# A cross-attention kernel whose unit of work becomes 1024 rows and half the heads, with the rounded copy of x made by VectorE

## The edit

A unit is now a pair of blocks (1024 rows, 8 tiles of 128) and half of the heads (8), so there are again 16 units, each with as many scores as a block had. Q, S and AV are done per unit, OUT per block of 512 rows as before, once both halves of the heads are there. AV's matmuls become 256 columns wide, with two groups of heads in place of four. The hi part of xT is copied by VectorE in place of ScalarE (but for the first block); the small addition of epsilon to the row sums goes from ScalarE to GpSimd, on two tiles at a time. K and Wq are prepared in halves of their columns. V is stored in DRAM in the layout in which it is used, with zeros, so that one transfer for each quarter brings it back in place of six. The last two tiles of the last block are finished by one VectorE operation each. The order of the work on every engine and in the DMA queue is written anew.

```diff
-        AT_hi = sb("AT_hi", [P, C, ROWS], FP32R)
-        QT_hi = sb("QT_hi", [P, 2, C, ROWS], FP32R)
-        E = sb("E", [P, T, H, KW], FP32)
-        TP = sb("TP", [P, NBLK, T, Q32], FP32)
+        AT_hi = sb("AT_hi", [P, 2 * T, 2, 2 * P], FP32R)
+        QT_hi = sb("QT_hi", [P, 2, 2, PAIR], FP32R)
+        E = sb("E", [P, T2, HH, KW], FP32)
+        TP = sb("TP", [P, NBLK, T2, Q32], FP32)
...
                 for kb in range(3):
                     for q in range(4):
                         part = slice(Q32 * q, Q32 * q + Q32)
                         for j in range(HG):
-                            u, par = divmod(HG * g + j, 2)
-                            last = mm(av_bank[DK * j:DK * j + DK, q, g * P:g * P + P],
-                                      Vp[part, b // BB % 2, par, kb, u, :],
-                                      TP[part, 5 * u + 2 * par + kb, :, :].rearrange("p t q -> p (t q)"),
+                            two, par = divmod(HG * gi + j, 2)
+                            last = mm(av_bank[DK * j:DK * j + DK, q, 2 * P * gi:2 * P * gi + 2 * P],
+                                      Vp[part, h, par, kb, two, :],
+                                      TP[part, 5 * two + 2 * par + kb, :, :].rearrange("p t q -> p (t q)"),
                                       start=(kb == 0), stop=(kb == 2), tile_position=(Q32 * q, DK * j))
...
-                cp(xT_hi[:, b % 2, cs, :], xT_raw[:, b % 2, cs, :], ACT.Copy).then_inc(xt_hi, 1)
+                nc.vector.tensor_copy(xT_hi[:, b % 2, cs, :], xT_raw[:, b % 2, cs, :]).then_inc(xt_hi, 1)
...
-                cp(sum_eps[:, t, :], rowsum[:, t, :], ACT.Identity, bias=sum_eps_c[:, :]).then_inc(sum_ready, 1)
+                nc.gpsimd.tensor_tensor(out=sum_eps[:, 2 * k:2 * k + 2, :].rearrange("p t h -> p (t h)"),
+                                        in0=rowsum[:, 2 * k:2 * k + 2, :].rearrange("p t h -> p (t h)"),
+                                        in1=sum_eps_c[:, :].broadcast_to((P, 2 * HH)), op=ALU.add).then_inc(sum_ready, 1)
...
+            def finish_row(b, i):
+                dve.wait_ge(centered, 4 * b + i + 1)
+                dve.wait_ge(rstd_ready, 4 * b + i + 1)
+                stt(out=Y[:, b % 2, i, :], in0=qo("OUT", b, i)[:, :], scalar=rstd[:, b % 2, i:i + 1],
+                    in1=b_row[:, :], op0=ALU.mult, op1=ALU.add).then_inc(finished, 1)
```

TensorE's order at the end, before and after:

```diff
-                elif s == 17:
-                    S(15, 2, 1), OUT(14, 0), S(15, 3, 0), S(15, 3, 1), OUT(14, 1), OUT(14, 2), OUT(14, 3)
-                elif s == 18:
-                    AV(15, 0), AV(15, 1), AV(15, 2), AV(15, 3)
-                elif s == 19:
-                    OUT(15, 0), OUT(15, 1), OUT(15, 2), OUT(15, 3)
+                elif s == 17:
+                    S(15, 3), AV(14, 1), S(15, 4), S(15, 5)
+                elif s == 18:
+                    OUT(13, 0), S(15, 6), S(15, 7)
+                elif s == 19:
+                    pass
+                elif s == 21:
+                    OUT(13, 1), OUT(13, 2), OUT(13, 3), AV(15, 0), AV(15, 1), OUT(14, 0), OUT(14, 1)
+                    OUT(14, 2), OUT(14, 3), OUT(15, 0), OUT(15, 1), OUT(15, 2), OUT(15, 3)
```

More of the change, by code:

```diff
@@ L38, with saves @@
           (1, 0, 16, 0, 16), (1, 1, 0, 16, 32), (1, 2, 0, 48, 29)]
+def saves(batch):
+    pieces = []
+    for par, kb, at, key, n in PIECES:
+        row = batch * SK + key
+        first = min(n, P - row % P)
+        pieces.append((row // P, row % P, par, kb, at, first))
+        if first < n:
+            pieces.append((row // P + 1, 0, par, kb, at + first, n - first))
+    return sorted(pieces)
+SAVES = [saves(batch) for batch in range(B)]
 def xattn_program(nc, xT, x, ctxT, mask, WqT, WkT, WvT, WoT, qk_b, bv, bo, ln_g, ln_b, out):
@@ new lines, in xattn_program, with own_finish @@
+        free_places = list(range(2 * T))
+        for u in range(NB):
+            for i in range(T):
+                AT_PLACE[u, i] = free_places.pop(0)
+            if u % 2 == 1:
+                free_places += [AT_PLACE[v, i] for i in range(T) for v in (u - 1, u)]
+        def own_finish(o, k):
+            return o == NB - 1 and k >= 2
+        QO_TURN = ((("OUT", 4, 1), ("Q", 1, 3), ("OUT", 4, 2), ("OUT", 4, 3), ("Q", 0, 0),
+                    ("Q", 0, 1), ("OUT", 3, 0), ("Q", 0, 2)),
+                   (("OUT", 4, 1), ("Q", 1, 3), ("OUT", 4, 2), ("OUT", 4, 3), ("Q", 0, 0),
+                    ("Q", 0, 1), ("OUT", 3, 0), ("Q", 0, 2), ("OUT", 3, 1)))
@@ L185, in xattn_program @@
         QO_ORDER = []
-        for s in range(-3, NB + 5):
-            turn = QO_EDGES.get(s, tuple((kind, s - lag, i) for kind, lag, i in QO_TURN))
+        for s in range(-3, NB + 6):
+            turn = QO_EDGES.get(s, tuple((kind, s - lag, i) for kind, lag, i in QO_TURN[s % 2]))
             QO_ORDER += [unit for unit in turn if has(unit[1])]
@@ L233, in store, with load_K @@
                     return
-                sp.wait_ge(normed, 4 * b + i + 1)
+                if own_finish(b, i):
+                    sp.wait_ge(finished, i - 1)
+                else:
+                    sp.wait_ge(normed, 4 * b + i + 1)
                 sp.dma_start(out_rows[4 * b + i], Y[:, b % 2, i, :]).then_inc(stored[b % 2][i], 16)
-            def load_K(batch):
-                if batch >= B:
+            def load_K(u):
+                batch, h = divmod(u, BB)
+                if not has(u) or h >= 2:
@@ L249, in load_K @@
                     rows = slice(DK * j, DK * j + DK)
[L250 to L254, removed]
-                    return
[L256 to L260, removed]
-                for q in range(4):
[L262 to L265, removed]
+                    sp.dma_start(Kd[rows, h, :, j, :].bitcast(FP32),
+                                 (K_dram if batch else K_raw)[rows, C * h:C * h + C, batch, :]).then_inc(Kd_loaded[h], 16)
@@ new lines, in load_V, with zero_V @@
+            def load_V(u):
+                batch, h = divmod(u, BB)
+                if not has(u) or h >= 2:
+                    return
+                sp.wait_ge(v_saved[batch], 16 * len(SAVES[batch]))
+                if batch:
+                    sp.wait_ge(av_ps, u - 1)
+                for q in range(4):
+                    sp.dma_start(Vp[Q32 * q:Q32 * q + Q32, h, :, :, :, :], V_dram[batch, :, h]).then_inc(Vp_loaded[h][q], 16)
+            def zero_V():
+                sp.wait_ge(Vp_zeroed, 1)
+                sp.dma_start(V_dram.rearrange("b r h a k u d -> (b r) (h a k u d)"),
+                             Vp[:, :, :, :, :, :].rearrange("p h a k u d -> p (h a k u d)")).then_inc(V_dram_zeroed, 16)
@@ new lines, in save_K, with save_V @@
+            def save_K():
+                sp.wait_ge(k_lo, C)
+                sp.dma_start(K_dram, K_raw).then_inc(k_saved, 16)
+            def save_V(batch):
+                sp.wait_ge(V_dram_zeroed, 16)
+                sp.wait_ge(v_ready, SAVES[batch][-1][0] + 1)
+                for i, row, par, kb, at, n in SAVES[batch]:
+                    sp.dma_start(V_dram[batch, at:at + n, :, par, kb, :, :],
+                                 V_st[row:row + n, i, :].rearrange("k (h u r d) -> k h u r d", h=2, r=2, d=DK)[:, :, :, par, :]) \
+                        .then_inc(v_saved[batch], 16)
@@ L269, in next_xT, with next_K, next_V @@
                     load_xT(b)
[L271 to L276, removed]
+            def next_K(u):
+                if u >= BB:
+                    load_K(u)
+            def next_V(u):
+                if u >= BB:
+                    load_V(u)
             sp.dma_start(ctx_raw, ctxT).then_inc(ctx_loaded, 16)
[L279 to L282, removed]
+            load_half("k", WkT, 0)
+            load_half("q", WqT, 0)
             load_xT(0)
             sp.dma_start(mask_i, mask).then_inc(mask_loaded, 16)
+            load_xT(1)
+            load_half("k", WkT, 1)
+            load_half("q", WqT, 1)
             for c in range(C):
@@ L305, in _ @@
-            for s in range(-3, NB + 5):
-                if s == -1:
-                    next_xT(0)
+            for s in range(-3, NB + 6):
+                if s == -3:
+                    next_xT(0), next_xT(1)
+                elif s == -1:
+                    pass
                 elif s == 1:
-                    pass
+                    load_K(0), save_K(), load_rows(0), load_K(1)
                 elif s == 2:
-                    next_rows(0)
+                    load_rows(1), save_V(0), save_V(1)
@@ L396, in qo_free, with Q @@
                     pe.wait_ge(centered, 4 * before[1] + before[2] + 1)
-            def Q(b, g):
-                if not has(b):
+            def Q(u, i):
+                if not has(u):
                     return
-                qo_free("Q", b, g)
-                if g == 0:
-                    pe.wait_ge(xt_lo, 2 * b + 2)
-                    if b == 0:
-                        pe.wait_ge(w_lo["q"], C)
-                cols = slice(g * P, g * P + P)
-                accumulate(qo("Q", b, g)[:, :],
```

(153 more changed lines are left out.)

918 lines of the change are left out of this document (508 added, 410 removed), and 5 rows, old and new, of the table QO_EDGES.

## What the kernel has to compute

```python
qh = _split_heads(q @ Wq.T + bq)
kh = _split_heads(k @ Wk.T + bk)
vh = _split_heads(v @ Wv.T + bv)
scores = jnp.einsum('bhqd,bhkd->bhqk', qh, kh) / scale
scores = jnp.where(mask == 0, jnp.asarray(-1000000000.0, scores.dtype), scores)
m = jnp.max(scores, axis=-1, keepdims=True)
e = jnp.exp(scores - m) * mask.astype(scores.dtype)
probs = e / (jnp.sum(e, axis=-1, keepdims=True) + 1e-09)
attn = jnp.einsum('bhqk,bhkd->bhqd', probs, vh)
attn = attn.transpose(0, 2, 1, 3).reshape(q.shape[0], -1, D)
out = attn @ Wo.T + bo
x = out + residual
mu = jnp.mean(x, axis=-1, keepdims=True)
var = jnp.mean((x - mu) ** 2, axis=-1, keepdims=True)
return (x - mu) / jnp.sqrt(var + 1e-05) * ln_g + ln_b
```

## The kernel as it stood

| what | value |
|---|---|
| median of 3 runs | 661.45 us (661.26 to 664.36) |
| profiled execution, its own time | 666.43 us |
| profiled execution, span | 664.6 us |
| mean granted TensorE clock | 0.967 of full |
| PE busy | 610.8 us, 92% |
| DVE busy | 530.4 us, 80% |
| ACT busy | 524.4 us, 79% |
| POOL busy | 424.5 us, 64% |

### Profiler output for the unedited kernel

How to read it: one execution, slowest core, us unless ns; L and a number is a source line. 1 busy time by engine, 2 the same in 40 slices (tenths; PEclk the granted TensorE clock), 3 DMA queues, 4 the chain that set the end, 5 groups by cost and what they waited for, 6 DMA issues and landing times.

```text
span 664.6 us, 21418 instructions
## 1 busy us (share of the span) xinstructions
PE 610.8 (92%) x8544; PEld 493.0 (74%) x8544; DVE 530.4 (80%) x800; ACT 524.4 (79%) x2362; POOL 424.5 (64%) x330
## 2 busy tenths in 40 slices
PE   5969469999998999999999999999999999998775
PEld 4757358787876878778887878788887878876654
DVE  5638469799795988879888989798898889799945
ACT  6469099697897799777979797987979797898721
POOL 3054134568497785857869595867677776856756
PEclk9979679999998999989999999999999999999878
DMA  8731430100723130714142331605041422021203
GB/s 313 236 122 25 128 117 1 65 2 34 209 89 114 50 143 4 216 32 146 49 127 67 96 98 37 196 20 192 2 152 42 129 97 96 35 96 36 95 17 113
DMA packets 36692, 63.79 MB, mean 96 GB/s; under 512 B 12675, under 2 KB 15139, under 8 KB 34544
## 3 DMA queue, kind: packets, MB, share of 16 engines
q1 hardware_dynamic: 36448, 62.42, 29.4%
q10 hardware_dynamic: 144, 0.00, 0.0%
HBM read 43.43 MB, written 18.67 MB: 93 GB/s over the span
## 4 chain that ended last, share of the span: by engine, by line
PE 77%; DVE 6%; DMA 4%; ACT 4%; SPq 3%; issue 3%; POOL 1%; POOLq 0%; DVEq 0%; ACTq 0%
PE qo_bank L360 52%; PE s_bank L360 15%; PE av_bank L445 11%; DMA xT_raw<-in_xT 3%; ACT E L555 3%; SPq L264 1%; DVE E L721 1%; DMA V_scratch<-V_st 1%; DVE neg_max L730 1%; SPq L202 1%; DVE AT_lo L757 1%; ACT xT_hi L536 1%; POOL xT_lo L942 1%; SPq L250 1%; DVE QT_lo L709 1%
## 5 line engine op out<-in xcount | busy, mean ns | idle before, releaser
L555 ACT ACTIVATE E<-E,neg_max 128x77 f32<-128x77 f32 x1024 | 352.0, 351 | 19.8 <-DVE neg_max L730 19.6
L961 POOL TENSOR_TENSOR E<-E,inv_sum 128x1232 f32<-128x1232 f32 x64 | 145.0, 2276 | 139.2 <-DVE inv_sum L738 139.2
L555 ACT ACTIVATION_READ_ACCUMULATOR E<-E,neg_max 128x1 f32 x1024 | 195.7, 191 | 0.0
L721 DVE TENSOR_TENSOR E<-s_bank,mask_bias 128x616 f32<-128x616 f32 x128 | 101.0, 789 | 51.4 <-PE s_bank L360 50.4
L360 PE MATMUL s_bank<-Kd,QT_hi 128*128 128x308 f32 x512 | 112.2, 305 | 0.0
L942 POOL TENSOR_TENSOR xT_lo<-xT_raw,xT_hi 128x1024 fp32r<-128x1024 f32 x30 | 71.1, 2391 | 57.4 <-ACT xT_hi L536 57.4
L445 PE MATMUL av_bank<-TP,Vp 32*32 32x128 f32 x6144 | 99.8, 281 | 8.5 <-issue 8.1
L730 DVE TENSOR_REDUCE neg_max<-E 128x8 f32<-128x624 f32 x128 | 99.9, 787 | 1.1
L360 PE MATMUL s_bank<-Kd,QT_lo 128*128 128x308 f32 x256 | 84.2, 329 | 16.2 <-DVE E L721 15.7
L749 DVE STREAM_TRANSPOSE TP<-E 128x1280 f32<-128x1280 f32 x64 | 95.3, 1492 | 3.2 <-POOL E L961 2.4
L445 PEld LDWEIGHTS av_bank<-TP,Vp 32*32 32x32 f32 x6144 | 72.7, 103 | 32.4 <-issue 25.9
(11 more groups left out here) (61 smaller groups left out, 800.8 us busy)
## 6 DMA issues: line engine op xcount, KB each, us to landing
Y<-in_x SPq DMA_DIRECT2D x16, 1024.0 KB, 5.9
out_y<-Y SPq DMA_DIRECT2D x64, 256.0 KB, 6.6
xT_raw<-in_xT SPq DMA_DIRECT2D x15, 1024.0 KB, 6.3
Vp<-V_scratch SPq DMA_DIRECT2D x48, 32.0 KB
K_scratch<-TP SPq DMA_DIRECT2D x1, 1232.0 KB, 5.6
E<-in_WkT SPq DMA_DIRECT2D x4, 256.0 KB, 6.3
Y<-in_WqT SPq DMA_DIRECT2D x4, 256.0 KB, 7.0
xT_raw<-in_xT SPq DMA_DIRECT2D x2, 512.0 KB, 7.6
```

The lines of the kernel that those rows point to most:

```text
L555: last = cp(e, e, ACT.Exp, bias=neg_max[:, t, h:h + 1], accum_out=rowsum[:, t, h:h + 1])
L721: tt(E[:, t, 8 * half:8 * half + 8, 0:SK].rearrange("p (g j) k -> p g j k", g=2), s_bank[:, :, 0:GK].rearrange("p g (j k) -> p g j k", j=H ...
L961: nc.gpsimd.tensor_tensor(out=e, in0=e, in1=inv_sum[:, t, :].unsqueeze(2).broadcast_to((P, H, SK)), op=ALU.mult).then_inc(probs_ready, 1)
```

## Forecast, written ahead of the run

The prediction took TensorE to bound the middle, with VectorE as full after the change. It took 2.2 us over about 15 units, 33 us, from 661.5 us, edges even: 628.5, predicted as 629 us, range 612 to 648.

## Measured

The kernel now needs 4.5% less time.

The changed kernel takes 632.5 us (median of 4 runs, 629.8 to 634.8) beside 661.4 us for the kernel before (661.2 to 664.4). The ratio is 0.955, with a 95% interval of 0.951 to 0.960: faster by 29 us. The profiled execution has a span of 631.2 us and a mean granted TensorE clock of 0.98.

What follows compares the result with a forecast made beforehand.

Steps and rivals of the forecast that it cites:

- TensorE bounds the middle: Middle of the kernel before: TensorE is the bound, busy 118.58 of 120 us, VectorE 101.92, ScalarE 104.12, GpSimd 86.43.
- Half as many AV records at 16.3 ns, 2.6 us gained a unit: AV on TensorE: 192 records a unit in place of 384, 3.1 us in place of 6.3, 2.6 us counted as gained.
- The copy of x costs VectorE 0.66 to 1.22 us: xT copy, two operations a unit: 0.66 to 1.22 us each on VectorE, bringing it to 32.4 to 33.5 us a unit.
- 34.4 us a unit, 2.2 us gained: Middle: TensorE needs 33.5 us a unit, imperfect interlocking makes it 34.4; 2.2 us gained, 33 us over about 15 units.
- Both edges even: Start and end: earlier start against OUT's wait for two units and eight OUT groups behind the last AV; counted as even.
- The way to a slower kernel: AV limited by columns, VectorE's copies costing 2.4 us in half the units, fill and tail adding 10: 690 us; slower 0.09.

## Review

### Why the prediction came out as it did

**The main cause.** The kernel became faster because AV became shorter inside new engine orders that could use it: matmuls of 256 columns in place of 128, half as many, brought AV from 6.3 to 4.2 us a unit and TensorE's busy time from 610.8 to 568.2 us. With only the width put back to 128 columns the changed kernel took 734.6 us in place of 632.5, slower than the kernel before. That 102 us is the worth of the width inside the new orders, not its share of the 29 us. In the old orders, AV brought to 4.3 us a block by leaving out a third of it took the kernel before from 662.4 to 647.5 us, 14.9 us. Moving one transfer of x ahead in the kernel before gave 5.4 us. Against the gain stood the copy of x on VectorE: back on ScalarE, it made the changed kernel 617.0 us, so that move cost 15.5 us. Without that move the change is thus worth 47 us (617.0 beside 664.0 for the kernel before), and the two parts that were tried alone in the kernel before make up 20 of them. The other 27 us came with the new unit and orders together with the wider AV, epsilon on GpSimd and the new layout of V; no run took them apart.

**TensorE bounds the middle.** Right, in the main: it was busy for 365.9 of 371.8 us there before the change. But of the 23.5 us of matmul time that leaving out a third of AV took away in the kernel before, only 14.9 us came back as time, so it was not the only bound.

**Half as many AV records at 16.3 ns, 2.6 us gained a unit.** Mis-sized, and for a wrong reason. The gain was 2.1 us: a record of 256 columns costs 21.9 ns. The step took 16.3 ns for the rate at which records are issued. With 64 columns and the same number of instructions a record cost 11.9 ns, so the columns counted already at 128, and the row of 16.3 ns could not carry "half the count, half the time". The allowance of 0.5 us for columns should have been 1.0.

**The copy of x costs VectorE 0.66 to 1.22 us.** This step failed. In the middle of the kernel it took 1.62 us in the mean, on an engine already at 85%. Both bounds came from VectorE's operations taken as if alone. The shortest copies took 0.68 us; those that met GpSimd's 2.3 us normalisation of the probabilities stood until it ended, and one took 2.93 us. Cut to 8 of 512 columns, the copies still had a median of 1122 ns (the shortest 159 ns) and the cut gave back only 9.3 us; on ScalarE it took 1.04 us and gave back 15.5. The Trainium skill says in "SBUF — State Buffer", section "Who interferes with whom", that VectorE's copy in a 2-port mode and a GpSimd operation take the same port pair, and that whichever comes first holds it for its whole instruction. The traces here agree, with 0.68 us for a copy alone and 2.93 us for the longest.

**34.4 us a unit, 2.2 us gained.** Mis-sized: the middle went from 37.2 to 35.8 us a unit, 1.4 us. VectorE's 34.0 and TensorE's 34.1 us of work a unit left 1.7 us that neither filled. The idea that two nearly full engines don't interlock perfectly held; its allowance was 0.9 us over TensorE's need, and 1.7 us was spent. With the copy of x back on ScalarE a unit took 34.5 us, so most of what was missing was the price of the copy.

**Both edges even.** Nearly so in the sum, by two large terms: 12.5 us won before the first AV result and 8.4 us lost behind the last, where eight OUT groups stand in place of four. From first to last AV result 29.3 us were won over 15 units, more than the middle's rate gives, since the first and last units went faster. That 628.5 us came so near the measured 632.5 is therefore luck in part: the middle's 1.4 us a unit makes 21 us over 15 units where 33 were forecast, and the faster first and last units (8 us) and the edges (4 us), both left at nothing, filled the gap.

**The way to a slower kernel** (AV limited by its columns, VectorE paying for the copies, a longer tail) had its three mechanisms right in kind: each was there, and each was smaller than the gain. A wait that the prediction had not counted is what came nearest to making it true: VectorE may not transpose the next unit's probabilities before AV is done with the last. The kernel before has the same wait and its orders hide it (0.8 us in 320 us with narrow matmuls). With AV at 9.3 to 9.6 us from first to last record, VectorE waited 28 to 36 us in 320 us for it, against 6.1 us in the changed kernel, and the kernel took 734 to 735 us whether AV's narrow records stood together or spread out. With a third of the narrow records left out, the wait was 8.3 us and the time 650.6 us.

**What stays open.** How the 102 us divide between that wait and the lower granted clock (0.91 and 0.94 in the two kernels with all of AV in narrow matmuls, 0.98 in the changed one) was not separated, and neither were the 18 us that the kernel with a third fewer narrow records keeps above the changed one. The 27 us of the new unit and orders named above were not taken apart either.

### What to carry to other kernels

A time per record that is read at one width says nothing of the limit: take a second width before you halve the count. When work moves to a fuller engine, price it with its neighbours: a copy of 0.68 us alone took 1.62 us in the mean beside GpSimd, and ScalarE, slower at it by itself, was 15.5 us cheaper for the kernel. And a part taken back in a kernel whose orders were arranged around it measures the part inside those orders; take the same part away in the old kernel too, before you name its share.

### What was not expected of the hardware

- Float32 matmuls on 32x32 tiles, 16 tiles in turn with new weights each time, cost 11.9, 16.3 and 21.9 ns a record at 64, 128 and 256 columns (two records a matmul).
- A kernel that gave TensorE less to do was slower: with AV cut to 64 columns the granted clock was 0.50 behind it, 11 matmuls of the full array passed in 3 us in place of 17, and the time was 7.6 us longer. That the clock alone did it was not tested.
- In 192 narrow records in a row TensorE paused for 1.4 us with nothing to wait for that the profile shows (19.3 us of such pauses in 320 us); in pieces of 96 only 2.4 us of them were left.
